# Attention scores issued one head at a time between other TensorE work, and queries reordered to chunk, token

**Trace summary.** One profiled execution on the slowest core, in us unless ns is written; L12 is line 12 of the kernel. 1 busy time (PEld: TensorE's weight loads), 2 busy tenths in 40 slices (PEclk: granted clock), 3 DMA queues, 4 the chain that ended last, 5 costly groups with the idle time before them and its releaser, 6 DMA issues.

```text
span 2275.7 us, 57844 instructions
## 1 busy us (share of the span) xinstructions
PE 2205.4 (97%) x21428; PEld 1967.5 (86%) x21428; DVE 1594.0 (70%) x4180; ACT 1492.4 (66%) x4300; POOL 1404.2 (62%) x1859
## 2 busy tenths in 40 slices
PE   5999999999999999999999999989999999999998
PEld 5888888888888888888888888878898989889897
DVE  4788778888788878887888788765555455554543
ACT  2788777877777777877787777774444444444442
POOL 5556755666666665676566566567565656565654
PEclk9999999999999999999999999999999999999999
DMA  5555665665565575576566556458565656555562
GB/s 168 124 135 122 149 140 132 144 135 140 125 157 125 132 158 133 124 151 140 134 147 139 131 137 153 113 152 240 157 209 158 205 165 199 171 186 181 174 194 48
DMA packets 341256, 342.98 MB, mean 151 GB/s; under 512 B 168725, under 2 KB 235331, under 8 KB 338928
## 3 DMA queue, kind: packets, MB, share of 16 engines
q1 hardware_dynamic: 309232, 288.97, 46.4%
q0 software_dynamic: 31744, 50.32, 11.6%
HBM read 158.77 MB, written 88.23 MB: 109 GB/s over the span
## 4 chain that ended last, share of the span: by engine, by line
PE 73%; DVE 9%; SPq 7%; DMA 6%; issue 4%; ACT 1%; POOL 1%; POOLq 0%; DVEq 0%; ACTq 0%
PE p_proj L324 12%; PE p_score L556 10%; PE p_turn L556 10%; PE p_turn L413 8%; PE p_proj L588 8%; SPq L1432 7%; PE p_proj L334 6%; PE p_score L399 5%; DVE prob L968 5%; PE p_att L434 4%; PE p_att L579 3%; DMA ks<-ks 2%; PE p_misc L533 2%; DVE xt L886 1%; PE p_misc L346 1%
## 5 line engine op out<-in xcount | busy, mean ns | idle before, releaser
L968 DVE CUSTOM_DVE_ANT_0 prob<-p_score,mask 128x384 f32<-128x384 f32 x768 | 577.1, 830 | 137.5 <-PE p_score L399 135.3
L689 ACT ACTIVATE prob<-prob,neg_max 128x384 f32<-128x384 f32 (+1 forms) x1024 | 595.2, 582 | 16.7
L413 PE MATMUL p_turn<-ident,prob 128*128 128x128 f32 x2816 | 428.0, 276 | 4.0 <-ACT prob L689 4.0
L324 PE MATMUL p_proj<-xt,wt 128*128 128x256 f32 x3072 | 396.1, 284 | 9.1 <-DVE xt L886 7.1
L324 PEld LDWEIGHTS p_proj<-xt,wt 128*128 128x128 f32 x3072 | 386.5, 191 | 16.4 <-issue 16.4
L399 PE MATMUL p_score<-ks,qn 96*128 96x384 f32 (+1 forms) x1024 | 342.5, 390 | 27.1 <-DVE row_max L968 16.9
L413 PEld LDWEIGHTS p_turn<-ident,prob 128*128 128x128 f32 x2816 | 329.5, 141 | 32.2 <-issue 6.5
L703 ACT ACTIVATE probT<-p_turn 128x512 f32<-128x512 f32 x448 | 262.8, 587 | 133.0 <-PE p_turn L413 132.6
L1233 POOL CAST stage<-stage 128x256 fp32r<-128x256 f32 x256 | 103.4, 404 | 262.2 <-ACT stage L658 260.0
L1246 POOL CAST qn<-q_land 96x1024 fp32r<-96x1024 f32 x128 | 260.7, 2038 | 0.4 <-DMA q_land<-q_land 0.4
L399 PEld LDWEIGHTS p_score<-ks,qn 96*128 96x128 f32 x1024 | 169.8, 191 | 85.9 <-DVE row_max L968 68.0
(11 more groups left out here) (157 smaller groups left out, 4211.8 us busy)
## 6 DMA issues: line engine op xcount, KB each, us to landing
q_land<-stage SPq DMA_DIRECT2D x512, 64.0 KB, 2.1
ks<-stage SPq DMA_DIRECT2D x512, 64.0 KB
wraw_first<-in_L_ffn_w_gate SPq DMA_DIRECT2D x32, 1024.0 KB, 8.2
res<-in_L_attn_x SPq DMA_DIRECT2D x64, 256.0 KB, 3.0
out_x<-res SPq DMA_DIRECT2D x64, 256.0 KB, 3.1
xn_rows<-xn SPq DMA_DIRECT2D x64, 256.0 KB, 3.2
q_land<-q_land SPq DMA_DIRECT2D x32, 512.0 KB, 4.3
ks<-ks SPq DMA_DIRECT2D x32, 512.0 KB, 4.7
```

Of the source, the lines that this page charges most:

```text
L324: m = e.matmul(p_proj[:, r, 0:QT], wt[:, which, a, k, f * P:(f + 1) * P], xt[:, b, k, :], start=i == 0, stop=i == 3 * KT - 1)
L413: m = e.transpose(p_turn[:, n % 2, g * P:(g + 1) * P], prob[:, (s * QH + g) % SR, jj * P:(jj + 1) * P], ident[:])
L689: a = e.activation(prob[:, slot, 0:wd], prob[:, slot, 0:wd], ACT.Exp, bias=neg_max[:, par, T, g:g + 1], scale=SCALE, accum_out=row_sum[:, ...
L968: e.tensor_tensor_reduce(prob[:, slot, 0:CH * wd].rearrange("p (t c) -> p c t", c=CH), p_score[:, g % 2, 0:CH * wd].rearrange("p (c t) -> ...
```

**Starting point.**

| | before |
|---|---|
| median of 3 runs | 2280.99 us |
| profiled execution: its own time | 2277.87 us |
| profiled execution: span | 2275.7 us |
| PE (TensorE matmul) busy | 2205.4 us, 97% |
| PEld (TensorE weight load) busy | 1967.5 us, 86% |
| DVE (VectorE) busy | 1594.0 us, 70% |
| ACT (ScalarE) busy | 1492.4 us, 66% |
| POOL (GpSimd) busy | 1404.2 us, 62% |
| of it 900 to 1100 us: PE / DVE busy | 195.58 / 163.86 of 200 us |
| `masked`, 384 columns | 768 times, 830 ns each |
| copy of the queries | 128 times, 2038 ns each |

**Task.**

```python
x = L0_attn_x                                   # 8, 1024, 512
xn = layernorm(x)
# attention: b, H=16, s=1024, D=32
q = (xn @ Wq.T + bq).reshape(b, H, s, D)        # k and v alike
mask = (j >= i - 128) & (j < i + 128)
scores = jnp.where(mask, qk, 0.0) * D ** -0.5   # masked scores are 0, not -inf
out = softmax(scores) @ v
# experts: top-1 of 32, capacity ceil(1.25*8192/32) = 320
g, u = buf @ w_gate, buf @ w_up
y = (silu(g) * u) @ w_down
x = x + out + (xn + gate * y[slot])
```

**Change tried.** The second of each pair of score products moves. The second product of the first pair goes behind the first half of the projection in the steps T = 0, 1, 2; the second of the last pair goes behind the turning of the middle block of probabilities, in every step. The query rows of a score product come in the order chunk, token in place of token, chunk: the copy that prepares them becomes two instructions of half the size, the mask is reordered once at the start by a product with a permutation matrix, and the rows that are added to the output are stored with the order undone in the DMA's address pattern.

```diff
-        qn = sb1("qn", [96, QT, CH], F32R)
+        reorder = prob[:, 1, 0:P].rearrange("p (c t) -> p c t", c=CH)
+        natural = prob[:, 2, :].rearrange("p (c t) -> p c t", c=CH)
+        qn = sb1("qn", [96, QH, NT, CH, TT], F32R)
...
+            def reorder_mask():
+                w.wait_ge(s_const, N_CONST)
+                e.matmul(p_att[:, 0:3 * P], prob[:, 1, 0:P], prob[:, 2, :], start=True, stop=True).then_inc(s_mask, 1)
...
                 e.matmul(p_score[:, g % 2, 0:CH * nj * TT],
-                         qn[:, row + T * TT:row + (T + 1) * TT, :].rearrange("p t c -> p (t c)"),
+                         qn[:, g, T].rearrange("p c t -> p (c t)"),
...
                 if more:
                     scores(s + 1, 0)
+                if more and (T >= 3 or not ahead):
                     scores(s + 1, 1)
                 chunk(q, T, 0)
+                if ahead and T < 3:
+                    scores(s + 1, 1)
                 chunk(q, T, 1)
...
                 turn_probs(s, 0)
                 if more:
                     scores(s + 1, 2)
+                turn_probs(s, 1)
+                if more:
                     scores(s + 1, 3)
-                turn_probs(s, 1)
                 weigh_pair(s)
...
+            def mask_out():
+                w.wait_ge(s_mask, 1)
+                e.tensor_copy(mask[:], p_att[:, 0:3 * P].rearrange("p (c t) -> p c t", c=CH)).then_inc(s_mask, 1)
...
-            made(e.memset(mask[:], 1.0))
+            made(e.memset(natural, 1.0))
+            made(e.memset(reorder, 0.0))
...
+            made(e.affine_select(out=reorder, in_=reorder, compare_op=ALU.not_equal, fill=1.0, base=0,
+                                 pattern=[[-1, CH], [-CH, TT]], channel_multiplier=1))
...
-                cut = slice(j * 2 * TT, (j + 1) * 2 * TT)
-                src = q_land[:].bitcast(F32).rearrange("p c (g t) -> p g t c", g=QH)
-                dst = qn[:].rearrange("p (g t) c -> p g t c", g=QH)
-                e.tensor_copy(dst[:, :, cut, :], src[:, :, cut, :]).then_inc(s_copy, 1)
+                for T in (2 * j, 2 * j + 1):
+                    src = q_land[:].bitcast(F32).rearrange("p c (g t) -> p g c t", g=QH)
+                    m = e.tensor_copy(qn[:, :, T], src[:, :, :, T * TT:(T + 1) * TT])
+                m.then_inc(s_copy, 1)
...
-                    e.dma_start(out_rows[tt * P:(tt + 1) * P, :], ao[:, t, :],
+                    e.dma_start(out_rows[tt * P:(tt + 1) * P, :].rearrange("(t c) e -> c t e", c=CH), ao[:, t, :],
                                 accum_op=ALU.add).then_inc(s_store[t], 16)
```

More of the change, by code:

```diff
@@ L219, in build @@
         s_v = [sem(f"s_v{i}") for i in range(2)]
-        s_copy = sem("s_copy")
+        s_copy, s_mask = sem("s_copy"), sem("s_mask")
         s_logit, s_logT, s_logturn, s_route = sem("s_logit"), sem("s_logT"), sem("s_logturn"), sem("s_route")
@@ L245, in build @@
             1, 2, 3, 5, 6, 8, 9, 11, 13, 15, 16, 17, 18)
-        N_CONST = 27
+        N_CONST = 29
         LAST_Q = NS - NT
@@ L594, in pe_program @@
                 turn_x(tt)
+            reorder_mask()
             for f in range(KT):
@@ L961, in masked @@
                 w.wait_ge(s_score, n + 1)
-                w.wait_ge(s_const, N_CONST)
+                w.wait_ge(s_mask, 2)
                 w.wait_ge(s_tab, 16)
@@ L1109, in dve_program @@
                 x_lo(tt)
+            mask_out()
             weights_lo(1)
@@ L1167, in pool_program @@
                                  pattern=[[-1, P]], channel_multiplier=1))
-            made(e.affine_select(out=mask[:], in_=mask[:], compare_op=ALU.is_ge, fill=0.0, base=0,
+            made(e.affine_select(out=reorder, in_=reorder, compare_op=ALU.not_equal, fill=1.0, base=0,
+                                 pattern=[[-1, CH], [-CH, TT]], channel_multiplier=1))
+            made(e.affine_select(out=natural, in_=natural, compare_op=ALU.is_ge, fill=0.0, base=0,
                                  pattern=[[1, CH], [CH, 3 * TT]], channel_multiplier=-1))
             w.wait_ge(s_const, done)
-            made(e.affine_select(out=mask[:], in_=mask[:], compare_op=ALU.is_gt, fill=0.0, base=2 * BAND,
+            made(e.affine_select(out=natural, in_=natural, compare_op=ALU.is_gt, fill=0.0, base=2 * BAND,
                                  pattern=[[-1, CH], [-CH, 3 * TT]], channel_multiplier=1))
```

**Effect.** The kernel needs nearly the same time, 0.25% more.

The changed kernel takes 2284.69 us (median of 20 runs, 2277.22 to 2299.59) against 2280.99 us (20 runs, 2272.58 to 2282.97): a ratio of 1.0025, 95% interval 1.0015 to 1.0035. By the ratio it is about 5.7 us (0.0025 x 2281) slower; the two medians lie 3.7 us apart. The ratio is not the quotient of the medians, and this document goes by the ratio throughout. The forecast was 2268 us, range 2250 to 2283. The profiled execution took 2279.4 us, its span 2277.7 us against 2275.7 us. It is one of the quickest of its kernel, 5 us under the median, so its trace shows less of what disturbs this kernel than most executions have.

The account below looks back on a forecast made before the run. The prediction took TensorE to bound the attention part, its idle time being waits for VectorE's masks. From 2281 us it took 14 us (0.45 us a chunk, 31 times) and added 1 us setup: 2268 us, range 2250 to 2283.

Parts of the forecast that it names:

- The bound: Attention part: TensorE bounds; its small idle time stands nearly all before score products waiting for VectorE's masks, 43.1 us per 1,000 us.
- nothing is won there: Tile 0's first pair, 0.90 us against 0.60 undisturbed: the following projection waits for VectorE's split anyway, so no saving.
- Tile 2: First pair of its step, 0.82 us against 0.60 undisturbed: second product waits behind a projection instead, saving 0.2 to 0.3 us.
- The late pair: Third step: second product waited 0.23 us idle (0.48 us for its weight load); a turned block of about 0.44 us fills that.
- The opposing case in the forecast: Statistics and routing steps: later second score delays full VectorE's chain; net 0.3 us over 31 chunks, 2290 us; slower 0.11.
- The parts off the path: GpSimd's query copy, two half-size instructions, nobody waits for it; setup's extra memset, select and TensorE product cost about 1 us.

**Why the prediction was wrong.**

The forecast was 2281 us less 14 us: 0.45 us saved in each of 31 chunks, because a projection or a turned block of probabilities between two score products would fill TensorE's waits for VectorE. Measured were 2284.69 against 2280.99 us, a ratio of 1.0025. Words used below: tile 0, 1 and 2 are the steps T = 0, 1, 2 of a chunk; an undisturbed chunk is the tenth shortest of the 30 distances between router products in a trace; late keys are waits of a chunk's first score for the transfer that doubles the keys.

**The main cause.** The order of the score products, and not the layout, made the kernel slower. With the new order alone and the old layout it took 1.0015 (1.0004 to 1.0026) of the time before; with the new layout alone 0.9996 (0.9984 to 1.0008). The order does two things. First, it saves nothing in an undisturbed chunk: 45.84 us against 45.78 us, which is 2 us over the kernel. Second, the rest of the 5.7 us seems to be there only when the transfers that add attention rows to the output run: with these cut to one row, the two kernels came to 2272.05 and 2271.71 us, 0.0006 apart with an error of 0.0018, where the full ones lie 0.0025 apart. That is likely and not shown, since the two distances differ by 0.0019 with an error of 0.0020.

**The bound was right, the freedom in it was not.** The forecast took TensorE as the bound and its waits for VectorE as time that a better order can win back. Of 43.1 us in 146 waits of the weight load (22 chunks), 32.9 us in 82 waits were left, and the waits of the matmul itself grew from 9.5 to 16.0 us. From the first score of the last step of a chunk to the next projection VectorE runs four masks and two splits without a gap. That takes 3.65 us before and 3.64 us after. There VectorE is the bound, and moving the score product did not shorten it.

**Tile 0: "nothing is won there" should have been a loss.** The forecast saw that the projection of tile 0 waits either way for VectorE's split of x (the low half of its input), and set the effect to zero. But the second score had been running inside this wait for nothing. Moved behind it, it costs its own length. From the start of the projection to the router product took 2.95 us before (706.48 to 709.43) and 3.12 us after (707.23 to 710.35): 0.17 us a chunk. With that pair put back side by side the undisturbed chunk fell to 45.69 us, 0.15 us less.

**Tile 2: right.** The forecast had 0.2 to 0.3 us; from the first score to the turned block it was 3.52 us before (719.27 to 722.79) and 3.31 us after (720.32 to 723.63), 0.21 us won.

**Tile 1: a term that was missing.** From its first score to the turning of the router's logits it was 3.42 us before (713.52 to 716.94) and 3.54 us after (714.43 to 717.97). The later second score pushes VectorE's work, and the weight load of the turning now waits 0.26 us for VectorE to free its bank: VectorE reads it behind the second mask, at 717.23 us now and at 715.37 us before. That is 0.12 us lost.

**The late pair: mis-sized.** A turned block of 0.44 us was to fill the wait of the fourth product in step 3. It did, and the wait came back one pair later: from the first product of the next pair to the projection it was 0.60 us before (730.56 to 731.16) and is 0.95 us now (731.01 to 731.96), with 0.23 us idle before the second product. VectorE masks all products in the same order and at the same rate. From the turned block of step 3 to the projection of step 4 it was 2.82 us before and 2.71 us after, 0.11 us won. With the late pair's new order and the new layout, but the first pair side by side, the undisturbed chunk was 45.75 us against 45.78 us.

**The sum of an undisturbed chunk.** +0.17 + 0.12 - 0.21 - 0.11 gives about -0.03 us, the stretches between add small amounts of both signs, and the whole is +0.06 us. The forecast was -0.45 us, 31 times, -14 us. This term is the step that failed: the wait was taken as TensorE's to win back, where VectorE sets it or where it came back one product later.

**What the forecast left out altogether: late keys and the clock.** In nine of 31 chunks of the kernel before, the first score sat idle for the transfer that doubles the keys, 7.8 us in all. In an undisturbed chunk that transfer was issued at 743.22 us, landed 4.3 us later, and its score began at 748.56 us, a slack of 1.1 us. In about half of the chunks there was none: the score began 0.2 to 0.3 us behind the landing. So the time follows the transfers as well as TensorE. The changed kernel with tile 0's pair put back side by side has the shortest undisturbed chunk of all (45.69 us) and still took 1.0014 of the time before; with the adds to the output cut it took 0.9966, and the kernel before with that cut 0.9975. The adds cost 5.7 us in the order before and 10 to 11 us in the two orders that split a first pair (0.0019 and 0.0023 more, with an error of 0.0020 each).

A part of how a late key costs more than its wait stands in the traces: at or just behind six waits of 1.6 to 3.0 us TensorE's granted clock fell to its lower level (0.5) for 3.4 to 10.2 us. It did so once in the trace of the changed kernel (chunk 50.28 us), three times with tile 0's pair together (20.5 us in all, chunks of 49.05 to 51.88 us), twice with the layout alone, and, between 65 and 1480 us, in no other trace. Among the 20 executions of the changed kernel the slowest (2299.59 us) had the lowest mean clock, 0.989, and the three below 2280 us had 0.995. How much of the 5.7 us the clock makes is not shown: the layout alone had two such stretches in its trace and no longer time, the new order alone had none in its trace and took 1.0015 of the time before. Why the new orders should have longer waits is open too. The first four of a chunk's six adds are issued at the same place, counted from the router product, to 0.2 us. The last two come 1.1 and 1.0 us earlier in the changed kernel, but about as early with the layout alone, which is not slower. One profiled execution of each kernel shows too few late chunks to find what moved.

**The opposing case in the forecast** was half right in kind: VectorE did pass the later score on to its successors, with 0.12 us at tile 1 and a wait that returned in step 4, but not with a net 0.3 us a chunk.

**The parts off the path: right.** The copies of the queries and the setup, forecast at 1 us, didn't matter. GpSimd's busy time fell by 118 us, and with the new layout alone the kernel took 0.9996 of the time before. The first router product stood at 42.47 us before and 42.72 us after.

**What to carry to other kernels.**

Before spreading work to fill a wait, ask whether the waiting engine is the bound in that stretch: where the engine waited for has no gap of its own, the wait only moves, and work that ran inside the wait for nothing has to be paid once it is taken out. Read a periodic kernel by the period of an undisturbed round and by its disturbed rounds apart: here a period was foretold to 0.02 us from a timeline, but with a slack of 0 to 2 us before a transfer a shorter period did not come back as a shorter time. The rounds that stick out of the row show which transfer is the second bound. Look at the granted clock in them too, and at several executions, since one trace can be the lucky or the unlucky one.

**What was not expected of the hardware.**

The copy of the queries, 96 x 1024 values, took 2039 ns on GpSimd with the innermost elements 1 KB apart in the source (chunk innermost), and as two of 96 x 512 with runs of eight neighbours 610 ns each (medians), so 40% less for the same values. Score products, weight loads and masks kept their durations (830 and 831 ns for a mask of 384 columns).

Moves of queries that are issued while GpSimd's adds of 256 KB are under way land later and hold up the next transfer of the chain: the issuing queue waited up to 3.7 us for them to land, and at most 2.8 us with the adds cut.

A wait of 2 to 3 us in TensorE can be followed by several microseconds at half the granted clock: after 3.04 us of idle time the clock stood at 0.5 for 3.4 us, and four products of 128 columns took 1.05 us in place of 0.60 us.
